# A layer-norm chain on one core: the scaling as two-scalar operations on centred rows, with the bias moved into the weights

**Profile.** One profiled execution on the slowest core, in us unless ns is written; L12 is line 12 of the kernel. 1 busy time (PEld: TensorE's weight loads), 2 busy tenths in 40 slices (PEclk: granted clock), 3 DMA queues, 4 the chain that ended last, 5 costly groups with the idle time before them and its releaser, 6 DMA issues.

```text
span 1864.2 us, 39526 instructions
## 1 busy us (share of the span) xinstructions
PE 1577.8 (85%) x10393; PEld 1269.4 (68%) x10393; DVE 1541.3 (83%) x5562; ACT 1210.6 (65%) x2556; POOL 1318.3 (71%) x1164
## 2 busy tenths in 40 slices
PE   3664199999999999999999999676549979999998
PEld 2553177777777777777777777565447768989986
DVE  5998999999999999999999999599993523444539
ACT  3775387777777778777777777277613335556652
POOL 3775377777877778877778777467647777755564
PEclk9998599999999999999999999899957999999999
DMA  9200000000000000000000000000021222222264
GB/s 267 84 0 1 1 1 0 0 0 0 0 0 0 0 0 0 0 0 0 0 0 0 0 0 0 0 2 0 8 89 52 67 76 83 87 75 71 69 189 127
DMA packets 81988, 62.84 MB, mean 34 GB/s; under 512 B 12752, under 2 KB 71120, under 8 KB 81936
## 3 DMA queue, kind: packets, MB, share of 16 engines
q1 hardware_dynamic: 72848, 43.48, 8.4%
q0 software_dynamic: 9088, 18.76, 3.0%
HBM read 28.89 MB, written 33.32 MB: 33 GB/s over the span
## 4 chain that ended last, share of the span: by engine, by line
DVE 39%; issue 27%; POOL 16%; PE 14%; ACT 2%; SPq 1%; DMA 1%; DVEq 1%; POOLq 0%; ACTq 0%
DVE cst L523 19%; POOL rows_in L1019 6%; DVE TH L515 6%; PE ps L1180 4%; PE ps L1169 4%; DVE vd L537 4%; POOL rows_out L1262 3%; POOL rstd L321 2%; POOL spare L338 2%; DVE X L1307 2%; PE ps L662 1%; DVE ps L507 1%; DVE vdd L546 1%; POOL nr L331 1%; POOL spare L330 1%
## 5 line engine op out<-in xcount | busy, mean ns | idle before, releaser
L662 PE MATMUL ps<-WT,GTr 128*128 128x128 f32 x3840 | 559.0, 289 | 0.0
L662 PEld LDWEIGHTS ps<-WT,GTr 128*128 128x128 f32 x3840 | 467.3, 192 | 109.6 <-issue 109.6
L639 POOL TENSOR_TENSOR vr<-vvar,half 128x16 f32<-128x16 f32 x120 | 348.0, 2900 | 190.7 <-DVE vvar L556 190.7
L644 POOL TENSOR_TENSOR wide<-wide,vr 128x512 f32<-128x512 f32 x360 | 418.9, 1191 | 9.4
L596 ACT ACTIVATE wide<-TH 128x512 f32<-128x512 f32 x480 | 307.3, 640 | 169.4 <-PE ps L675 86.9
L523 DVE BATCH_NORM_STATS2 cst<-wide 128x6 f32<-128x128 f32 x1920 | 411.9, 274 | 2.0 <-ACT wide L596 2.0
L675 PE MATMUL ps<-ident,wide 128*128 128x128 f32 x1920 | 297.3, 278 | 95.3 <-POOL wide L644 91.6
L601 ACT COPY GTr<-ps 128x512 f32<-128x512 f32 x480 | 281.5, 587 | 77.5 <-PE ps L675 77.4
L515 DVE TENSOR_TENSOR TH<-ps,TH 128x512 f32<-128x512 f32 x480 | 322.5, 672 | 0.0
L675 PEld LDWEIGHTS ps<-ident,wide 128*128 128x128 f32 x1920 | 221.9, 142 | 117.9 <-issue 53.2
L590 ACT ACTIVATE TH<-ps 128x512 f32<-128x512 f32 x480 | 285.7, 595 | 10.5 <-DVE ps L507 10.5
(11 more groups left out here) (186 smaller groups left out, 2338.2 us busy)
## 6 DMA issues: line engine op xcount, KB each, us to landing
small<-rows_in SPq DMA_DIRECT2D x78, 130.0 KB, 2.2
rows_in<-empty SPq DMA_DIRECT2D x2, 4940.0 KB, 20.1
X<-in_x SPq DMA_DIRECT2D x8, 512.0 KB, 7.4
wide<-rows_out SPq DMA_DIRECT2D x16, 256.0 KB, 5.3
spare<-rows_out SPq DMA_DIRECT2D x16, 256.0 KB, 4.8
out<-X SPq DMA_DIRECT2D x16, 256.0 KB, 2.3
rows_out<-cap,ydst POOLq DMA_INDIRECT x156, 2.3
spare<-in_L_ffn_W1p SPq DMA_DIRECT2D x8, 256.0 KB, 5.5
```

The lines of the kernel that those rows point to most:

```text
L639: nc.gpsimd.tensor_tensor(vr[:, k, :], vvar[:, k, :], half[:, 0:16], ALU.pow).then_inc(fs["pow"], 1)
L644: nc.gpsimd.tensor_tensor(gg, gg, vr[:, k, lo:hi].unsqueeze(2).broadcast_to([P, hi - lo, C]), ALU.mult).then_inc(fs["scaled_p"], 1)
L662: last = nc.tensor.matmul(ps[:, j, i * C:(i + 1) * C], GTr[:, 4 * r + j, i * P:(i + 1) * P], WT[:], start=False, stop=(i == 3), skip_group ...
```

**Timings so far.**

| what | before |
|---|---|
| time, median of 3 runs | 1869.14 us |
| span of the profiled execution | 1864.2 us |
| busy share of the span: TensorE, VectorE, ScalarE, GpSimd | 85%, 83%, 65%, 71% |
| busy in the 400 us from 600 to 1000 us: TensorE, VectorE, ScalarE, GpSimd | 381.75, 400.00, 314.47, 319.32 us |
| granted TensorE clock from 600 to 1000 us | 1.00 |

**Computes.**

```python
def step(h, _):
    h = h + 0.01 * jnp.tanh(h)
    h = h * jax.nn.sigmoid(h)
    h = _layernorm(h, ln_w, ln_b)      # (h - mu) * rsqrt(var + EPS) * w + bias, over 128 columns
    h = jnp.einsum('bsc,dc->bsd', h, W) + b
    return (h, None)
x, _ = jax.lax.scan(step, x, None, length=30)
```

**Patch.** Each tile is now scaled by one instruction with two scalars per row: it adds the negated mean `vnm` and multiplies by `vr`. GpSimd does this for twelve tiles of a set, one instruction each, and VectorE for the last four. The rows carry a factor: `vvar` is now C times the variance plus EPS, so the scaled rows are smaller by sqrt(C). ScalarE adds the constant `SHIFT` in the copy behind the transpose, and the weights hold the bias as a value added to each of their columns, so that the matmul of bf16 rows is dropped. The statistics of a set are closed with `vnm` in place of `vv`, all before the scaling, but for `vvar`. In the preparation, the splitting of the bias into three bf16 rows is dropped.

```diff
+SHIFT = C ** -0.5
-POOL_SCALES = 14
...
@@ chain_vector, slot @@
                     nc.vector.tensor_tensor(vs2[:, k, :], f6[:, :, 2], f6[:, :, 5], ALU.add).then_inc(fs["var"], 1)
+                    v.wait_ge(fs["var"], M * 5 + 1)
+                    nc.vector.scalar_tensor_tensor(out=vdd[:, k, :], in0=vd[:, k, :], scalar=C / 4, in1=vd[:, k, :],
+                                                   op0=ALU.mult, op1=ALU.mult).then_inc(fs["var"], 1)
+                    if not (isinstance(M, int) and M < 2):
+                        v.wait_ge(fs["scaled_p"], M * 3 - 3)
+                    nc.vector.scalar_tensor_tensor(out=vnm[:, k, :], in0=vd[:, k, :], scalar=0.5, in1=f6[:, :, 1],
+                                                   op0=ALU.mult, op1=ALU.subtract).then_inc(fs["var"], 1)
                 if lag2:
                     v.wait_ge(fs["pow"], L - 1)
-                    gg = GG[:, (r - 2) % 4].rearrange("p j (t c) -> p (j t) c", t=4)[:, POOL_SCALES:16, :]
-                    nc.vector.tensor_tensor(gg, gg, vr[:, r % 2, POOL_SCALES:16].unsqueeze(2).broadcast_to([P, 16 - POOL_SCALES, C]),
-                                            ALU.mult).then_inc(fs["scaled_v"], 1)
-                if lag1:
-                    v.wait_ge(fs["var"], M * 5 + 1)
-                    nc.vector.tensor_tensor(vdd[:, k, :], vd[:, k, :], vd[:, k, :], ALU.mult).then_inc(fs["var"], 1)
-                    v.wait_ge(fs["var"], M * 5 + 2)
-                    nc.vector.tensor_scalar(vv[:, k, :], vs2[:, k, :], 1.0 / C, EPS, ALU.mult,
-                                            ALU.add).then_inc(fs["var"], 1)
+                    for i in range(4):
+                        t = 12 + i
+                        gg = GG[:, (r - 2) % 4, 3, i * C:(i + 1) * C]
+                        last = nc.vector.tensor_scalar(gg, gg, vnm[:, r % 2, t:t + 1], vr[:, r % 2, t:t + 1], ALU.add,
+                                                       ALU.mult)
+                    last.then_inc(fs["scaled_v"], 1)
...
                     v.wait_ge(fs["var"], M * 5 + 4)
-                    if not (isinstance(M, int) and M < 2):
-                        v.wait_ge(fs["pow"], M - 1)
-                    nc.vector.scalar_tensor_tensor(out=vvar[:, k, :], in0=vdd[:, k, :], scalar=0.25, in1=vv[:, k, :],
-                                                   op0=ALU.mult, op1=ALU.add).then_inc(fs["var"], 1)
+                    nc.vector.scalar_tensor_tensor(out=vvar[:, k, :], in0=vs2[:, k, :], scalar=C * EPS, in1=vdd[:, k, :],
+                                                   op0=ALU.add, op1=ALU.add).then_inc(fs["var"], 1)
@@ chain_scalar, copy @@
-                nc.scalar.copy(GTr[:, 4 * r + j, :], ps[:, 4 + j, :]).then_inc(fs["gt"], 1)
+                nc.scalar.activation(GTr[:, 4 * r + j, :], ps[:, 4 + j, :], ACT.Copy, bias=SHIFT).then_inc(fs["gt"], 1)
@@ chain_pool, slot @@
                     p.wait_ge(fs["scaled_v"], M - 1)
-                    p.wait_ge(fs["scaled_p"], M * 3 - 3)
                 nc.gpsimd.tensor_tensor(vr[:, k, :], vvar[:, k, :], half[:, 0:16], ALU.pow).then_inc(fs["pow"], 1)
                 p.wait_ge(fs["pow"], M + 1)
+                p.nop(nofuse=True)
                 for j in range(3):
-                    lo, hi = 4 * j, (4 * j + 4 if j < 2 else POOL_SCALES)
-                    gg = GG[:, r].rearrange("p j (t c) -> p (j t) c", t=4)[:, lo:hi, :]
-                    nc.gpsimd.tensor_tensor(gg, gg, vr[:, k, lo:hi].unsqueeze(2).broadcast_to([P, hi - lo, C]),
-                                            ALU.mult).then_inc(fs["scaled_p"], 1)
+                    for i in range(4):
+                        t = 4 * j + i
+                        gg = GG[:, r, j, i * C:(i + 1) * C]
+                        last = nc.gpsimd.tensor_scalar(gg, gg, vnm[:, k, t:t + 1], vr[:, k, t:t + 1], ALU.add, ALU.mult)
+                    last.then_inc(fs["scaled_p"], 1)
@@ chain_tensor: z, tr @@
-                nc.tensor.matmul(ps[:, j, :], ones3[:], vrow[:], start=True, stop=False, skip_group_check=True)
                 for i in range(4):
                     last = nc.tensor.matmul(ps[:, j, i * C:(i + 1) * C], GTr[:, 4 * r + j, i * P:(i + 1) * P], WT[:],
-                                            start=False, stop=(i == 3), skip_group_check=True)
+                                            start=True, stop=True)
...
                 else:
-                    t_.wait_ge(fs["scaled_p"], M * 3 + 3)
                     t_.wait_ge(fs["scaled_v"], M + 1)
@@ prep_vector @@
-            link(nc.vector.tensor_scalar(fWc[:], fWw[:], fmean[:], HS, ALU.subtract, ALU.mult))
-            link(nc.vector.tensor_scalar(v3[:, 3:4], fsum[:, 1:2], fb_c[:], HS, ALU.add, ALU.mult))
...
+            link(nc.vector.tensor_scalar(fWc[:], fWw[:], fmean[:], HS / SHIFT, ALU.subtract, ALU.mult))
+            link(nc.vector.tensor_scalar(fv[:], fsum[:, 1:2], fb_c[:], HS / (C * SHIFT), ALU.add, ALU.mult))
+            link(nc.vector.tensor_scalar(fWc[:], fWc[:], fv[:], None, ALU.add))
```

More of the change, by code:

```diff
@@ L96, in build_program @@
         WT = sb("WT", [P, C])
[L97 to L100, removed]
+        fv = sb("fv", [P, 1])
         Wr_s = sb("Wr_s", [P, E])
@@ L158, in build_program @@
         vdd = sb("vdd", [P, 2, 16])
-        vv = sb("vv", [P, 2, 16])
+        vnm = sb("vnm", [P, 2, 16])
         vr = sb("vr", [P, 2, 16])
@@ L699, in prep_vector @@
             nc.vector.memset(half[:], -0.5).then_inc(s_c, 1)
-            nc.vector.memset(ones3[:], 1.0).then_inc(s_c, 1)
             v.wait_ge(s_w1, 16 * 5)
@@ L731, in prep_vector @@
             link(nc.vector.tensor_scalar(fmean[:], fsum[:, 0:1], 1.0 / C, None, ALU.mult))
-            link(nc.vector.tensor_scalar(fWc[:], fWw[:], fmean[:], HS, ALU.subtract, ALU.mult))
-            link(nc.vector.tensor_scalar(v3[:, 3:4], fsum[:, 1:2], fb_c[:], HS, ALU.add, ALU.mult))
[L735 to L742, removed]
-            v.wait_ge(s_prepT, 5)
[L744 to L749, removed]
+            link(nc.vector.tensor_scalar(fWc[:], fWw[:], fmean[:], HS / SHIFT, ALU.subtract, ALU.mult))
+            link(nc.vector.tensor_scalar(fv[:], fsum[:, 1:2], fb_c[:], HS / (C * SHIFT), ALU.add, ALU.mult))
+            link(nc.vector.tensor_scalar(fWc[:], fWc[:], fv[:], None, ALU.add))
+            v.wait_ge(s_prepT, 5)
+            nc.vector.tensor_copy(WT[:], ps[:, 0, 0:C]).then_inc(s_ready, 1)
+        PREP = 5 + 10 + 8
         def prep_tensor(t_):
@@ L762, in prep_tensor @@
             t_.wait_ge(s_prep, PREP)
-            nc.tensor.transpose(ps[:, 0, 0:C], fWc[:], ident[:])
-            nc.tensor.matmul(ps[0:3, 1, 0:C], v3[:, 0:3], ident[:], start=True, stop=True).then_inc(s_prepT, 1)
+            nc.tensor.transpose(ps[:, 0, 0:C], fWc[:], ident[:]).then_inc(s_prepT, 1)
         rows_in = [nc.dram_tensor(f"rows_in{h}", (NCH * R, CR), F32, kind="Internal").ap() for h in range(PARTS)]
```

**Outcome.** New time over old: 1.027, so slower.

| what | before | after |
|---|---|---|
| time, median | 1869.14 us | 1919.08 us (four runs, 1918.15 to 1923.93) |
| ratio to the kernel before | | 1.027, 95% interval 1.0256 to 1.0285 |
| span of the profiled execution | 1864.2 us | 1916.7 us |
| mean distance of two `pow` in the chain (119 distances) | 8.04 us | 8.53 us |
| busy from 600 to 1000 us: TensorE, VectorE, ScalarE, GpSimd | 381.75, 400.00, 314.47, 319.32 us | 309.48, 352.56, 295.73, 391.69 us |

The change made the kernel 2.7% slower. The distance of two `pow` is the slot of the chain; it is taken from the starts of the first and the last of the 120, 212.8 and 1170.0 us before, 213.5 and 1228.4 us after. That is 119 x 0.485 = 58 us more. About 5 us of it came back behind the last `pow`, because the chain's last output started 20.8 us after it (it starts at 1249.2 us) in place of 26.3 us (1196.3 us).

The account below looks back on a forecast made before the run. VectorE was taken to bound the chain, its slot going from 8.0 to 7.9 us over 120 slots; with 2 us less preparation, 1869 - 120 x 0.1 - 2 gave about 1855 us, between 1770 and 1940.

Parts of the forecast that it names:

- The step that failed: GpSimd's twelve scalings: 0.35 us each estimated from a 288 ns row, 4.2 us for twelve, GpSimd needing 7.4 us.
- the hold-ups: VectorE's small operations and scalings beside GpSimd's scalings: held up eight times for up to 0.35 us, stretch about 2.4 us.
- The way in which the time could end on the other side: GpSimd's two-scalar instruction takes 0.45 us, its round of 8.6 us sets the slot, about 1940 us; chance of slower 0.43.
- the likeliest case: Whole kernel: VectorE still sets the slot, 7.9 us, giving 1855 us; chance of faster 0.50.
- The 2 us of shorter preparation: Preparation before the chain: 2 us less, subtracted in the sum from 1869 us.
- VectorE's own work: VectorE's stretch from `vd`: four small operations 0.35 us and four two-scalar ones 1.1 us, 1.4 us unhindered.
- The rest of VectorE's slot: VectorE's statistics and `hp`, outside the stretch from `vd`: 5.5 us, which stay.
- only cleared its way: TensorE without the bf16 matmul, about 0.32 us in each of four groups: nearly full but had waits, so only clears its way.

Follow-up runs that it names:

- the kernel with the four forms: Changed kernel with GpSimd's scalings in four forms: two scalars on 128 columns, two scalars on 256, one scalar, constants; 1841.98 us (one run).

**Why the prediction was wrong.**

The main cause of the slowdown is the time of GpSimd's two-scalar instructions. One takes about 0.46 us for a tile of 128 x 128 and twelve 5.46 us; with 2.89 us for the reciprocal roots and 0.18 us between, GpSimd's round, from one set's reciprocal roots to the next set's, is 8.53 us, longer than the 8.04 us that a slot of the chain took before, and it sets the slot. GpSimd was busy 391.69 of 400 us in the chain after the change, 319.32 before. With constants in the instruction in place of the two scalars of a row, so that the row's mean and factor are left out of these twelve tiles, and nothing else altered, the kernel took 1810.46 us instead of 1919.08 us, because each scaling then took 0.3 us and the round no longer set the slot.

**The step that failed** was the size of that instruction. The prediction had no row for it, took the nearest, a select of the same shape at 288 ns, and estimated 0.35 us. That gave GpSimd a round of 7.4 us, under VectorE's 7.9 us, and with it 1855 us. The instruction measured 0.46 us (437 ns at the least, 467 ns on average), twelve of them some 1.25 us more than estimated, and this moved the limit from VectorE to GpSimd. Of the 1.25 us, about 0.9 us is the instruction by itself (one every 0.43 us where nothing disturbs it), and about 0.3 us is that it gets longer beside VectorE's work, for which the prediction had no term: it let the hold-ups fall on VectorE alone. Both parts count, as the instructions by themselves make a round of 8.2 us, only just above the old slot.

The way in which the time could end on the other side was named with its price: 0.45 us for an instruction, a round of 8.6 us, 1940 us. That is what came, with 1919 us; of the 21 us between them, the slot that grew by 0.485 us in place of 0.6 us explains 14 us and what came back behind the last round 5 us. That its 0.45 us was so close is in part luck, since it counted no hold-up of GpSimd. The mechanism was in the text, and the likeliest case was put on the wrong side of it because 288 ns came from an instruction that reads no scalars per row. An instruction with constants did take 294 ns here, close to that row; the two scalars added about 0.17 us. The 2 us of shorter preparation, a term of the sum, did not show: the first round started at 213.5 us after the change and at 212.8 us before.

**VectorE's own work was sized right.** 1.4 us from the first small operation to the last of the four scalings was forecast, and 1.4 us measured in a slot of the changed kernel in which VectorE was not held up there (604.03 to 605.47 us, where the next work starts). The rest of VectorE's slot was put at 5.5 us and is 5.56 us in the kernel before and in the one with constants on GpSimd. In that one VectorE was the limit again with a slot of 7.59 us, between the forecast 7.0 us unhindered (the prediction's own terms, 5.5 and 1.4 us, add up to 6.9) and 7.9 us hindered.

**The hold-ups were sized wrongly, and in the changed kernel about half of them fell on GpSimd.** Eight waits of VectorE of up to 0.35 us were forecast, about 1 us a slot. In the changed kernel VectorE's stretch was 0.14 us longer on average than the 1.44 us of its undisturbed work, and `vvar`, the operation that ends a set's statistics, took 0.31 us on average in place of 0.15 us; most small operations took 0.17 to 0.19 us in the midst of GpSimd's scalings. That is about 0.3 us a slot. GpSimd's instructions became longer by as much: 0.62, 0.52 and 0.53 us beside VectorE's small operations and scalings (604.1 to 605.7 us), 0.44 us where VectorE did other work. That the one causes the other is read from where the long ones lie; no run separates it. VectorE was held up more in the kernels where it was the limit: by 0.16 us on each of three operations with constants on GpSimd, about 0.5 us a slot, and by about 0.6 us a slot where VectorE had six tiles and GpSimd ten, which kept that kernel at 1880.92 us. The Trainium skill, page "SBUF — State Buffer", section "SBUF: two separate sides", says that a GpSimd instruction and a VectorE instruction with two inputs in SBUF, or in a mode that uses two ports, take turns at a shared pair of ports: whichever starts first has it for its whole instruction, and the other waits. These traces agree in that either engine's instructions can be the longer ones; that the wait is always for a whole instruction they do not show, as GpSimd's scalings grew by only 0.08 us beside VectorE's, of which each took 0.34 us. What decides which of the two waits was not tested here.

**TensorE was judged right.** Taking the bf16 matmul away only cleared its way, as forecast (309.48 of 400 us busy in place of 381.75), and shortened nothing. The granted clock fell from 1.00 to 0.90 in that stretch, which looks like a cause. With the matmul put back it was 1.00 again and the kernel took 1922.83 us.

**Why the two-scalar form was not simply worse than the old one:** with the old broadcast multiplication on GpSimd for twelve tiles and all the rest of the change kept, the kernel took 1896.74 us, still 27 us more than before the change. There VectorE is the limit: its first two small operations take 0.57 and 1.07 us beside the long GpSimd instructions, and it has four scalings (1.1 us) where it had one of two tiles (0.41 us where it wasn't held). From `vd` to the end of the scalings that is 2.72 us a slot, 2.44 us before the change. So the change costs in two places, and the larger one, GpSimd's round, covers the smaller. With short instructions on GpSimd the second cost is gone: with the constants the same stretch took 1.97 us.

**What to carry to other kernels.**

When work moves to an engine in a form that has no row of its own, the price of that form decides the sign; work out at which price the limit changes sides (here 0.41 us, where the round reaches the old slot of 8.04 us) and give the chances by that, rather than go on with one estimate from a cheaper relative. One long instruction over four tiles and four short ones over a tile each do not cost the same on GpSimd: three broadcast multiplications took 3.04 us, twelve two-scalar instructions on the same tiles 5.52 us. Where two engines hold each other up, a sum needs a term for it on both sides: here about 0.3 us a slot came on GpSimd, for which the sum had none. A granted clock that falls after a change can be the mark of an engine that now waits; give it its work back and see if the time moves.

**What the runs showed of the hardware that was not expected.**

On GpSimd an instruction with one scalar per row and one operation took 597 ns on 128 x 128, more than with two scalars and two operations (462 ns) and twice that with two constants (294 ns). The timeline of the kernel with the four forms:

```profile
599.25 1.77 POOL L645 TENSOR_SCALAR wide<-wide,vnm,vr 128x128 f32<-128x128 f32 x4 [0.19 <-POOL vr L637]
601.00 1.12 POOL L649 TENSOR_SCALAR wide<-wide,vnm,vr 128x256 f32<-128x256 f32 x2
602.10 1.18 POOL L651 TENSOR_SCALAR wide<-wide,vr 128x128 f32<-128x128 f32 x2
603.26 0.56 POOL L653 TENSOR_SCALAR wide<-wide 128x128 f32<-128x128 f32 x2
```

Here a two-scalar instruction takes 1.77 / 4 = 0.44 us on 128 columns and 1.12 / 2 = 0.56 us on 256, so by these two figures 128 columns are 0.12 us, 0.9 ns each, and 0.32 us, most of the instruction, do not depend on the columns. The least durations in the whole trace, 431 and 545 ns, give 0.9 ns too. The Trainium skill, page "GPSIMD Engine Reference", section "Elementwise — side-by-side cycle accounting", gives 1.03 cycles for each element of a loop with at most two operations ("For k ≤ 2 the body is RD/WR-port-bound at 1.03 cyc/elem"); with the 1.2 GHz of the same page of the Trainium skill that is 0.86 ns, an estimate, and this trace agrees for the part by columns. Why one scalar took longer than two stays open.

TensorE's granted clock stood at 0.90 on average between 600 and 1000 us in the changed kernel, in which TensorE sat idle before the transposes for up to 2.2 us. After one idle of 2.15 us it was 0.51 from 605.76 to 608.50 us, close to the lower of its two levels (1.2 and 2.4 GHz); the four transposes took 1.08 us and the eight passes behind them 1.92 us, where others take 0.60 and 1.06 us.
